# A four-layer graph kernel: the last layer's first block multiplied inside the third layer's row loop

**Trace summary.** The page is one execution under the profiler, slowest core; times in us unless marked ns, Lnnn a source line. Parts: engine busy times, 40 slices in busy tenths (PEclk is TensorE's granted clock), DMA queues, the critical chain, the costliest instruction groups (busy, mean ns, idle before and its releaser), DMA issues.

```text
span 1828.5 us, 16487 instructions
## 1 busy us (share of the span) xinstructions
PE 1667.7 (91%) x5732; PEld 949.9 (52%) x5732; DVE 1308.7 (72%) x1255; ACT 1015.4 (56%) x818; POOL 316.5 (17%) x241
## 2 busy tenths in 40 slices
PE   5979999999885688888888899999899999999998
PEld 3634444444332577777777754444344444444443
DVE  4798887788878999999999602212289999963331
ACT  2598888887999888888988710000044544500000
POOL 1000000000223111212112112000001010157770
PEclk9989999999998898899998999999899999999999
DMA  9788888887562333344333469888600000099994
GB/s 327 239 293 299 278 279 287 277 285 278 181 204 95 130 147 144 144 146 183 144 144 144 147 217 319 276 281 276 196 0 0 12 0 11 11 305 356 362 366 138
DMA packets 158571, 362.09 MB, mean 198 GB/s; under 512 B 8481, under 2 KB 17569, under 8 KB 154289
## 3 DMA queue, kind: packets, MB, share of 16 engines
q1 hardware_dynamic: 112466, 276.86, 44.0%
q10 hardware_dynamic: 40176, 69.74, 11.5%
q0 software_dynamic: 5872, 14.75, 2.5%
HBM read 355.01 MB, written 6.31 MB: 198 GB/s over the span
## 4 chain that ended last, share of the span: by engine, by line
PE 56%; DVE 22%; issue 12%; ACT 8%; DMA 1%; POOL 1%; SPq 0%; DVEq 0%; ACTq 0%; POOLq 0%
PE ps L446 23%; PE ps L420 11%; PE ps L433 10%; DVE work L1180 7%; PE ps L559 3%; DVE adj_ring L1108 3%; DVE adj_ring L1105 3%; PE ps L551 3%; ACT adj_ring L795 3%; DVE work L1184 3%; ACT work_small L791 1%; DVE work L1049 1%; ACT work L805 1%; ACT work L791 1%; PE ps L478 1%
## 5 line engine op out<-in xcount | busy, mean ns | idle before, releaser
L637 PE MATMUL ps<-work 128*128 128x512 f32 x512 | 264.2, 598 | 4.7 <-ACT work L866 4.7
L420 PE MATMUL ps<-adj_ring,table_a 128*128 128x512 f32 x512 | 231.5, 598 | 2.0 <-DVE table_a L980 1.0
L559 PE MATMUL ps<-work,table_a 128*128 128x256 f32 x1024 | 229.6, 383 | 2.9 <-ACT table_a L713 2.9
L551 PE MATMUL ps<-ident,adj_ring 128*128 128x128 f32 x1024 | 148.1, 306 | 89.2 <-ACT adj_ring L795 53.2
L446 PE MATMUL ps<-adj_ring,table_b 128*128 128x512 f32 x512 | 223.5, 593 | 1.6 <-POOL work L1303 1.6
L446 PE MATMUL ps<-adj_ring,table_a 128*128 128x512 f32 x512 | 221.3, 592 | 1.1 <-ACT table_a L887 1.1
L433 PE MATMUL ps<-work,table_b 128*128 128x512 f32 x432 | 201.2, 614 | 12.6 <-ACT work L755 12.6
L559 PEld LDWEIGHTS ps<-work,table_a 128*128 128x128 f32 x1024 | 194.8, 193 | 28.9 <-ACT table_a L713 3.1
L551 PEld LDWEIGHTS ps<-ident,adj_ring 128*128 128x128 f32 x1024 | 132.3, 158 | 105.0 <-ACT adj_ring L795 56.8
L1273 POOL TENSOR_TENSOR small<-small,columns 128x4 f32<-128x4 f32 x16 | 57.8, 3614 | 639.2 <-DVE small L1000 639.2
L446 PEld LDWEIGHTS ps<-adj_ring,table_a 128*128 128x128 f32 x512 | 96.7, 190 | 120.4 <-issue 120.4
(11 more groups left out here) (168 smaller groups left out, 2151.9 us busy)
## 6 DMA issues: line engine op xcount, KB each, us to landing
adj_ring<-in_adjT SPq DMA_DIRECT2D x192, 1024.0 KB, 6.4
adj_ring<-in_adjT ACTq DMA_DIRECT2D x64, 1024.0 KB, 5.6
adj_ring<-in_adj SPq DMA_DIRECT2D x32, 2048.0 KB, 7.6
work<-in_inlT SPq DMA_DIRECT2D x8, 512.0 KB, 12.4
x_feat<-in_x SPq DMA_DIRECT2D x4, 512.0 KB, 10.4
f_bc<-f_row SPq DMA_DIRECT2D x1, 2048.0 KB
table_plain<-h_stage POOLq DMA_DIRECT2D x8, 256.0 KB, 3.9
table_a<-table_plain POOLq DMA_DIRECT2D x1, 2048.0 KB, 15.8
```

The lines of the kernel that those rows point to most:

```text
L420: mm = nc.tensor.matmul(bank(0), Ga[:, CT * c + k, :], A[:, n % STREAMS, k * BW:(k + 1) * BW], start=False, stop=c == NC - 1 and k == CT - 1)
L551: mm = nc.tensor.transpose(turn[q % 2][:, t, :], row_of(r)[:, j * P:(j + 1) * P], ident[:, :])
L559: mm = nc.tensor.matmul(acc(g, h * 256, 256), Ga[:, j, :], src[:, j - NT // 2 * part, :], start=j == 0, stop=j == NT - 1)
L637: nc.tensor.matmul(bank(j), z_st[u], zT[:, j * BW:(j + 1) * BW], start=True, stop=False)
```

**Starting point.**

| | us |
|---|---|
| time, median of 3 runs (1826.57 to 1829.82) | 1828.97 |
| the profiled execution, its own time | 1830.24 |
| the profiled execution, its span | 1828.5 |
| PE busy (91%) | 1667.7 |
| DVE busy (72%) | 1308.7 |
| ACT busy (56%) | 1015.4 |
| PE, fourth layer's first stream, line 446 with `table_b` (x512) | 223.5 |
| PE, products of the third layer, line 559 (x1024) | 229.6 |
| PE, turning the weights, line 551 (x1024) | 148.1 |

**Computes.**

```python
def _L2_gnn_ref(inlayer, inlayer2, adj_mat, W1, w2, b2, w3, b3):
    in_fts = jnp.einsum('ne,he->nh', inlayer2, W1)
    f1 = in_fts @ w2 + b2
    f2 = in_fts @ w3 + b3
    logits = adj_mat * (f1[:, None] + f2[None, :])
    bias_mat = -1000000000.0 * (1.0 - (adj_mat > 0).astype(jnp.float32))
    coefs = jax.nn.softmax(jax.nn.leaky_relu(logits, 0.01) + bias_mat, axis=1)
    return coefs @ inlayer

def _L3_gnn_ref(x, A, W1, b1, W2, b2, sigma, k):
    def _lap_mul(A, x):
        d = 1.0 / jnp.sqrt(jnp.sum(A, axis=-1))
        return d[:, None] * (A @ (d[:, None] * x))
    z = jax.nn.leaky_relu(_lap_mul(A, x) @ W1 + b1, negative_slope=0.1)
    sq = jnp.sum(z * z, axis=-1)
    d2 = jnp.maximum(sq[:, None] + sq[None, :] - 2.0 * (z @ z.T), 0.0)
    S = jnp.exp(-jnp.sqrt(d2 + 1e-10) / (2.0 * sigma))
    ...  # keep the k = 4 largest of each row
    return _lap_mul(S + A, x) @ W2 + b2

h = jnp.maximum(_layernorm(x), 0.0)
x = x + _L2_gnn_ref(h, L2_gnn_inlayer2, adj, ...)
h = jnp.maximum(_layernorm(x), 0.0)
x = x + _L3_gnn_ref(h, adj, ...)
```

**Change tried.** The first block of the fourth layer's first stream (block 0) no longer goes through the ring. A 1 MB region of `work` (8 KB in each partition), `early`, takes its chunks one at a time. In group `g` of the third layer's row loop, from `g = 2` on, the four products of chunk `g - 2` stand one by one between the other work of TensorE: after the half block that ends the group before, after the first half block, after the turned result rows, and after the group's last turn. Chunk 6 follows the loop, and chunk 7 stands after chunk 6 of block 1, together with the waits for the last table's copy and for the constants. The banks of PSUM are dealt out anew: the third layer's sum has one bank instead of two, the streams' two sums have banks 2 and 3. VectorE's loop over the blocks has its first turn unrolled, and TensorE's loop starts at block 3, with blocks 1 and 2 written out.

```diff
+        early = Q[:, 2048:4096]
...
-        def acc(b, off=0, w=BW):
-            return ps[:, bass.ds((b % 2) * BW + off, w)]
-        epi, epi2 = bank(2), bank(7)
+        def acc(b):
+            return ps[:, bass.ds((b % 2) * BW + 2 * BW, BW)]
+        acc2 = bank(0)
+        epi, epi2 = bank(1), bank(7)
...
+            def load_early(c):
+                if c:
+                    sp.wait_ge(used[3], c)
+                sp.dma_start(early.rearrange("p (t i) -> p t i", t=CT),
+                             adjT_v[:, CT * c:CT * (c + 1), 0:BW]).then_inc(early_in, 16)
...
                 load_row(r)
+                if r >= EARLY_ROW and (r - EARLY_ROW) % BT == 0:
+                    load_early((r - EARLY_ROW) // BT)
             for c in range(NC):
                 sp.wait_ge(p_turned, 4 * (NT - RS + c // 2 + 1))
-                load_chunk(0, c)
-            with sp.Fori(1, NB) as b:
+                load_chunk(1, c)
+                if c == 5:
+                    load_early(NC - 2)
+            load_early(NC - 1)
+            with sp.Fori(2, NB) as b:
...
+            def early_product(c, k):
+                if k == 0:
+                    pe.wait_ge(early_in, 16 * (c + 1))
+                    pe.wait_ge(g_ok[2], c + 1)
+                mm = nc.tensor.matmul(acc(0), Gb[:, CT * c + k, :], early[:, k * BW:(k + 1) * BW],
+                                      start=c == 0 and k == 0, stop=c == NC - 1 and k == CT - 1)
+                if k == CT - 1:
+                    mm.then_inc(used[3], 1)
+            def beside_weights(g, k):
+                if g >= 2:
+                    early_product(g - 2, k)
...
                     half_block(g - 1, 1, 1)
+                beside_weights(g, 0)
                 turn_weights(g * BT + 1)
                 if g == 0:
                     pe.wait_ge(h_rows[1], NB)
                 else:
                     t1_attention(g - 1)
-                if g > 1:
-                    pe.wait_ge(acc_copied[2], g - 1)
+                if g:
+                    pe.wait_ge(acc_copied[2], g)
                 half_block(g, 0, 0)
+                beside_weights(g, 1)
                 turn_weights(g * BT + 2)
                 half_block(g, 0, 1)
                 if g:
                     turn_rows(2, g - 1)
+                beside_weights(g, 2)
                 turn_weights(g * BT + 3)
+                beside_weights(g, 3)
                 if g:
                     last_tables(g - 1)
                 half_block(g, 1, 0)
...
-            stream(0, 3, Gb, slot, landed(0),
+            def early_end():
+                pe.wait_ge(g4_st, NB)
+                pe.wait_ge(l3_const, 4)
+                spread_d(0)
+                for k in range(CT):
+                    early_product(NC - 1, k)
+            for k in range(CT):
+                early_product(NC - 2, k)
+            stream(1, 3, Gb, slot, landed(0),
                    {0: lambda: t1_attention(NB - 1), 3: lambda: turn_rows(2, NB - 1),
-                    5: lambda: last_tables(NB - 1)}, wait_table=lambda c: pe.wait_ge(g_ok[2], c + 1))
-            pe.wait_ge(g4_st, NB)
-            pe.wait_ge(l3_const, 4)
-            with pe.Fori(1, NB) as b:
+                    5: lambda: last_tables(NB - 1), 6: early_end},
+                   wait_table=lambda c: pe.wait_ge(g_ok[2], c + 1))
+            stream(2, 3, Gb, slot, landed(0),
+                   {2: lambda: squares(0), 4: lambda: spread_d(1), 7: lambda: squares(1)})
+            with pe.Fori(3, NB) as b:
...
             dve.wait_ge(l3_const, 4)
-            with dve.Fori(0, NB) as b:
+            def propagated(b):
...
-                dve.wait_ge(used[3], b * NC + NC)
+                if isinstance(b, int):
+                    dve.wait_ge(used[3], 2 * NC - 1)
+                else:
+                    dve.wait_ge(used[3], b * NC + NC)
...
+            propagated(0)
+            with dve.Fori(1, NB) as b:
+                propagated(b)
```

More of the change, by code:

```diff
@@ L49 @@
 AHEAD = 2
+EARLY_ROW = 11
 UNITS = ([(c, i) for c in range(NC - 1) for i in range(WIDE)] + [(c, WIDE) for c in range(NC - 1)]
@@ L226, in gnn_kernel @@
         consts = sem("consts")
+        early_in = sem("early_in")
         dconst = sem("dconst")
@@ L437, in stream @@
             def stream(b, L, G, src, wait_chunk, hooks, wait_table=None):
-                if not isinstance(b, int):
+                if not isinstance(b, int) or b >= 2:
                     pe.wait_ge(acc_copied[L], b - 1)
@@ L453, in landed @@
             def landed(layers):
-                return lambda b, c: pe.wait_ge(chunk_in[c], b * 16 + 16 * (layers * NB + 1))
+                return lambda b, c: pe.wait_ge(chunk_in[c], b * 16 + 16 * layers * NB)
             def slot(c, k):
@@ L558, in half_block @@
                 for j in range(NT // 2 * part, NT // 2 * (part + 1)):
-                    mm = nc.tensor.matmul(acc(g, h * 256, 256), Ga[:, j, :], src[:, j - NT // 2 * part, :],
+                    mm = nc.tensor.matmul(acc2[:, h * 256:(h + 1) * 256], Ga[:, j, :], src[:, j - NT // 2 * part, :],
                                           start=j == 0, stop=j == NT - 1)
@@ L808, in copy_result @@
                 hold(act, (m_done, b * 4 + 4), (g_mm[2], b))
-                nc.scalar.activation(yT[:, :], acc(b), ACT.Copy).then_inc(acc_copied[2], 1)
+                nc.scalar.activation(yT[:, :], acc2, ACT.Copy).then_inc(acc_copied[2], 1)
             def normal_rows2(b):
```

**Outcome.** Run time stayed within half a per cent, down by 0.49%.

The changed kernel takes 1820.20 us (median of 5 runs, 1817.95 to 1820.72), the kernel before 1828.97 us. The ratio is 0.9951, with a 95% interval of 0.9939 to 0.9963: 8.8 us less, inside the range, and little more than half of the 15 us of the sum. The span of the profiled execution went from 1828.5 to 1818.1 us.

The account below looks back on a forecast made before the run. It took VectorE to pace the third layer's row loop and TensorE alone the fourth layer's first stream. The sum 20.6 - 2 - 3.6 = 15 us less gave 1814 us; it predicted 1815 us, between 1810 and 1822 us.

Parts of the forecast that it names:

- the range: Whole kernel: the predicted time of 1815 us was to lie between 1810 and 1822 us.
- the 15 us of the sum: Whole kernel: 20.6 us leave the stream, 2 and 3.6 us come back, so 15 us less, 1814 us.
- Chunks at 3.43 us, six of them, leave the stream: Fourth layer's first stream: six chunks of its first block move into the row loop, so it loses 20.6 us.
- Loads and banks cost nothing: Later ring loads and new PSUM banks: no further cost, as the ring is seven chunks ahead.
- VectorE does not wait, except by tenths: Third layer's row loop: TensorE's free 17 us per 100 absorb 20.6 us; VectorE waits only tenths of a microsecond.
- The end of the loop gives back 2 us: Row loop's last group: single 0.86 us products before the last exponential and after the last turn start the stream 2 us later.
- TensorE waits 3.5 us more for the constants: After the last tables: one chunk instead of two precedes GpSimd's constants, so TensorE waits about 3.5 us more.
- The way to 1835 us: Row loop: six groups each 3.4 us longer return the 20.6 us, end losses remain, about 1835 us; slower had chance 0.03.

**Why the sum said 15 us and the chip nine.**

**The main cause.** The change takes six chunks of 3.43 us, 20.6 us, out of a stream in which TensorE was always busy, and it gained only 8.8 us because it gave back about 12 us by the order of work: 5.5 us in the row loop, where TensorE's single products, strewn over each group, made VectorE wait (3.6 us) and the loop end later (1.8 us), and 6.4 us at TensorE's wait for GpSimd's constants (4.0 us more idle time, and 2.4 us of slow clock behind it). With the same work in two other orders (all four products of a chunk in TensorE's wait for the fourth row's exponential, and the constants written before GpSimd waits for the last table) both losses went: the kernel took 1804.1 us beside 1829.2 us for the kernel before, 25.1 us less. Between VectorE's first row and the stream's end it was 24.3 us: the 20.6 us of the six chunks, and 3.7 us that the kernel before loses too (1.8 us at the loop's end, its own 1.6 us wait for the constants and 0.3 us behind that wait).

**"Chunks at 3.43 us, six of them, leave the stream": right.** With the constants written early, the stretch from the first chunk behind the loop to the stream's end was 22.5 us shorter than before the change, six chunks and the 1.9 us of the old wait. Loads and banks cost nothing: with the loads kept and the products of chunks 0 to 5 left out, VectorE's 31 rows took 442.75 us against 442.76 us before.

**"VectorE does not wait, except by tenths": this step failed.** VectorE waited three times for the turned attention result, 0.97, 1.28 and 1.40 us, and the loop grew by 3.6 us. The reasoning was by average: TensorE had 17 us of 100 free, so the products would fall into the free time. But the free time lies at places. In one group of the kernel before (57.1 us from one addition to the next, 906.31 to 963.41) TensorE waits 4.4 us for the fourth row's exponential and 5.5 us in all, four times, for ScalarE's copies. Of the four single products one stood in the long wait, and the one ahead of the turned result fell into a short one. The one behind the group's last turn fell into none: it delayed the tables that ScalarE copies before it starts the next row's exponential. ScalarE of the kernel before, and under it of the changed one, in the sixth group (line 795 or 837 is the exponential, 819 or 861 the tables' copy):

```profile
926.15 3.70 ACT L795 ACTIVATE adj_ring<-adj_ring,small 128x4096 f32<-128x4096 f32 x1
...
938.42 1.14 ACT L819 ACTIVATE table_b<-ps,small 128x128 f32<-128x128 f32 x4 [0.85 <-PE ps L478]
...
939.92 3.73 ACT L795 ACTIVATE adj_ring<-adj_ring,small 128x4096 f32<-128x4096 f32 x1
```

```profile
926.21 3.70 ACT L837 ACTIVATE adj_ring<-adj_ring,small 128x4096 f32<-128x4096 f32 x1
...
940.98 1.14 ACT L861 ACTIVATE table_b<-ps,small 128x128 f32<-128x128 f32 x4 [2.03 <-PE ps L493]
...
942.46 3.73 ACT L837 ACTIVATE adj_ring<-adj_ring,small 128x4096 f32<-128x4096 f32 x1
```

From one exponential to the next it is 13.77 us before and 16.25 us after, 2.5 us more. TensorE's own rows show of what: the product after the turn took 1.18 us there, and the second half of the turn 3.32 us in place of 2.01. The low clock behind the wait met the two kernels at different places. Before, TensorE idled 4.4 us, the granted clock was 0.50 from 930 to 932 us, and the first half was slow (3.40 us) while ScalarE was not yet ready to copy it; the second half had 1.00. In the changed kernel the first half still had 1.00 (1.97 us) and the second 0.50 (936.0 to 937.7 us). What places the low clock earlier or later the traces do not show. The late exponential makes the next row's turn late, then the half block, then the result that VectorE adds one row later:

```profile
961.96 0.60 PE L464 MATMUL ps<-ident,y_turned 128*128 128x128 f32 x4
963.41 1.13 DVE L1125 SCALAR_TENSOR_TENSOR x_feat<-ps,small,x_feat 128x128 f32<-128x128 f32 x4
```

```profile
964.50 0.60 PE L479 MATMUL ps<-ident,y_turned 128*128 128x128 f32 x4
965.22 1.13 DVE L1167 SCALAR_TENSOR_TENSOR x_feat<-ps,small,x_feat 128x128 f32<-128x128 f32 x4 [1.28 <-PE ps L479]
```

In the four groups from 811 us on the two exponentials were 16.01, 14.62, 16.25 and 16.18 us apart in the changed kernel, and VectorE waited 0.97, 0, 1.28 and 1.40 us. The slow half of the turn alone was not enough: the kernel before shows 15.87 us once, and the one with the products left out 16.00 us once, and VectorE waited for neither. With only the product behind the last turn moved, to behind the turned rows, VectorE's rows were 2.1 us and the loop's end 1.9 us shorter, and the kernel took 1814.9 us; with the product directly ahead of the turned result moved, nothing changed (1820.0 us); with all four in the wait for the exponential, VectorE's rows took 442.76 us again and the kernel 1810.7 us. What made the other 1.5 us is not shown by a run of its own; the product ahead of the third turn, still in its place, is the likely one.

The Trainium skill, in "PSUM — Partial Sum Buffer", section "Engine vs sequencer instructions", says that the queues of ScalarE, VectorE and GpSimd are strict FIFO, and that TensorE's matmuls start and complete in program order. The traces agree: ScalarE's exponential had its input when VectorE began the next row, at 936.87 us, and started at 942.46 us because the tables' copy, which waited 2.03 us for TensorE, stood ahead of it.

**"The end of the loop gives back 2 us": right.** It was 1.8 us, and the two single products named stand on the path with 0.86 us each: 20.24 us from the last turned result to the last exponential in place of 19.38, and 0.86 us between the last turn and the tables. But the first can be hidden. With only the product behind the turn moved, all of the 1.8 us went, because VectorE did not wait ahead of its last row: the turned result then came 4.81 us ahead of that row and not 3.80.

**"TensorE waits 3.5 us more for the constants": right in cause, short in size.** The wait, read as 1.5 us, was 1.6 us before, and it went to 5.6 us, 4.0 us more, where the sum had 3.6: one chunk less of cover, 3.43 us, and from the constants to TensorE's start 1.16 us in place of 0.60, as VectorE's 0.89 us of diagonals now stand inside the wait. The sum left out what follows: the granted clock was 0.50 until 1109 us and 16 instructions took 2.4 us longer. With the constants written 18 us sooner the wait and the slow clock both went, and the kernel took 1812.7 us. In the kernel before, the wait of 1.6 us at the same place left the clock at 1.00 in the trace, so no row of it warned of this one; those after its 4.4 us waits for the exponential did (16 turns in 3.40 us beside 2.01).

The Trainium skill, in "TensorE: Matmul & The Clock Gate", section "What's actually happening", says that the gate has two states, 1.2 GHz when the array was idle and 2.4 GHz when it was busy. This case agrees: the granted clock of the stretch after the 5.6 us wait is 0.50 and later 1.00, and the same four products took 4.69 and 3.43 us.

**The ledger.** 20.6 - 3.6 - 1.8 - 4.0 - 2.4 = 8.8 us, against 9.0 us from VectorE's first row to the stream's end in the two traces. That the time still lay between 1810 and 1822 us is owed to the width of the range: the 3.6 us of VectorE's waits and the 2.4 us of slow clock had no term in the sum. The way to 1835 us that was named, each group longer by its whole chunk, did not occur; its mechanism did, in three of the six groups and at a third of the size.

**What to carry to other kernels.**

Free time of an engine is at places, not in percentages: look up which wait holds it and put the added work right there, behind the last thing that others are waiting for. Six times four products of 0.86 us cost VectorE nothing inside a 4.4 us wait, and 5.5 us in all when strewn around it. When a change takes work out of a stream, look at what that work was hiding: two chunks had covered the making of the constants, one no longer did, and one order altered on GpSimd was worth 8.0 us, nearly as much as the whole change; 1.6 us of it was a wait that the kernel before had too. Price a new wait of TensorE with the slow stretch behind it, as other waits of the same trace show it.

**What the runs showed of the hardware that was not expected.**

Keeping TensorE at work through the last row's wait for the exponential made the turn behind it faster. In the kernel before it idles 4.3 us, and the granted clock of the next 5.6 us is 0.74:

```profile
1038.40:1042.70 4.30, 0.00 (x0) 0.00 (x0) 0.00 (x0) 4.28 (x3) 0.00 (x0) 0.94 0.01 4
1042.70:1048.30 5.60, 5.32 (x34) 5.09 (x35) 0.18 (x1) 2.96 (x3) 0.00 (x0) 0.74 0.00 0
```

With all four products in that wait (idle 0.94 us) the clock is 1.00 throughout:

```profile
1036.00:1044.20 8.20, 7.02 (x42) 4.70 (x40) 0.18 (x1) 6.75 (x6) 0.00 (x0) 1.00 0.39 128
```

The last row's turn, from the exponential's end to the tables, then took 4.2 us (1040.04 to 1044.25) in place of 5.6 us (1042.73 to 1048.29), and 4.2 us again when the constants were written early as well. With the products left out, and the wait empty, it took 6.4 us at a clock of 0.56. It is the larger part of the 1.8 us by which the loop's end became shorter than before the change.

In the groups before the last row the slow clock only moved. There ScalarE first works on the next row, so TensorE waits a second time, 2.55 us, between the halves of the turn. With all four products in the first wait, the first half of the turn at 926.10 us took 1.97 us in place of 3.40, but the second half, at a granted clock of 0.50 from 932 to 934 us, took 3.23 us in place of 2.01, and the next exponential came 15.38 us after the last one instead of 13.77. VectorE did not wait even so.
